# Bias sums and transposes regrouped at the start of a mixture-of-experts tail

**Profile.** One profiled execution on the slowest core, in us unless ns is written; L12 is line 12 of the kernel. 1 busy time (PEld: TensorE's weight loads), 2 busy tenths in 40 slices (PEclk: granted clock), 3 DMA queues, 4 the chain that ended last, 5 costly groups with the idle time before them and its releaser, 6 DMA issues.

```text
span 210.6 us, 3301 instructions
## 1 busy us (share of the span) xinstructions
PE 191.2 (91%) x1026; PEld 145.4 (69%) x1026; DVE 151.8 (72%) x504; ACT 67.6 (32%) x179; POOL 111.0 (53%) x153
## 2 busy tenths in 40 slices
PE   6999999999999999999999999889999979999500
PEld 2768788687777877867786786676787767778300
DVE  0547265988798798899979879979748204699970
ACT  2123212341523241442143245123231162566440
POOL 2345135313757565578277547557462750467673
PEclk9999999999999999999999999999999999999975
DMA  6999999983714824002292185290375189712211
GB/s 187 284 366 429 293 378 418 395 301 92 311 40 107 325 84 150 3 0 100 50 353 100 50 277 195 103 364 37 124 227 228 49 256 360 284 37 92 81 36 52
DMA packets 12153, 40.10 MB, mean 190 GB/s; under 512 B 1901, under 2 KB 5249, under 8 KB 10824
## 3 DMA queue, kind: packets, MB, share of 16 engines
q1 hardware_dynamic: 9520, 34.41, 46.0%
q0 software_dynamic: 2096, 5.05, 6.6%
q10 hardware_dynamic: 520, 0.44, 0.7%
HBM read 28.62 MB, written 12.62 MB: 196 GB/s over the span
## 4 chain that ended last, share of the span: by engine, by line
issue 27%; POOL 24%; PE 23%; DVE 12%; DMA 8%; ACT 2%; POOLq 1%; SPq 0%; DVEq 0%
DMA slot_rows<-disp,slot 5%; PE psW L936 4%; POOL zw L295 4%; POOL hb L269 3%; PE psTB L850 3%; POOL x_sb L299 3%; POOL slot_rows L314 3%; POOL disp L263 3%; POOL rstd_b L259 2%; POOL rstd_y L259 2%; DMA wx_sb<-in_wx 2%; PE psKV L906 2%; DMA arena<-slot_rows 2%; POOL nmb L290 1%; DVE stats_z L774 1%
## 5 line engine op out<-in xcount | busy, mean ns | idle before, releaser
L936 PE MATMUL psW<-ring 128*128 128x256 f32 x256 | 60.3, 381 | 0.0
L936 PEld LDWEIGHTS psW<-ring 128*128 128x128 f32 x256 | 47.6, 190 | 6.7 <-issue 0.9
L314 POOL DMA_INDIRECT slot_rows<-disp,slot x16 | 16.2, 1015 | 12.7 <-issue 5.1
L384 POOL DMA_INDIRECT out_x<-disp,arena x16 | 16.5, 1029 | 6.9 <-issue 5.7
L263 POOL TENSOR_TENSOR disp<-xres,rows 128x512 f32<-128x512 f32 x8 | 10.3, 1286 | 16.6 <-DVE o_sb L597 16.6
L850 PE MATMUL psTB<-arena,wc 128*128 128x256 f32 x64 | 15.6, 386 | 1.2 <-DVE xres L559 1.2
L913 PE MATMUL psP<-wo_sb,oT 128*128 128x264 f32 x64 | 16.0, 393 | 0.0
L906 PE MATMUL psKV<-win_sb,hd 128*128 128x512 f32 x32 | 15.1, 593 | 0.0
L913 PEld LDWEIGHTS psP<-wo_sb,oT 128*128 128x128 f32 x64 | 11.7, 190 | 3.2 <-issue 1.3
L850 PEld LDWEIGHTS psTB<-arena,wc 128*128 128x128 f32 x64 | 11.6, 190 | 3.2 <-issue 1.9
L404 ACT ACTIVATE x1T<-psTB 128x512 f32<-128x512 f32 x8 | 4.8, 597 | 27.2 <-PE psTB L850 27.2
(11 more groups left out here) (172 smaller groups left out, 421.7 us busy)
## 6 DMA issues: line engine op xcount, KB each, us to landing
ring<-in_w12in SPq DMA_DIRECT2D x8, 2048.0 KB, 9.0
slot_rows<-disp SPq DMA_DIRECT2D x8, 514.0 KB, 7.5
arena<-slot_rows SPq DMA_DIRECT2D x7, 514.0 KB, 7.6
out_x<-x_sb SPq DMA_DIRECT2D x8, 256.0 KB, 4.0
arena<-in_x_fm SPq DMA_DIRECT2D x1, 1024.0 KB, 9.3
x_sb<-in_x_tok SPq DMA_DIRECT2D x1, 1024.0 KB, 11.4
win_sb<-in_win SPq DMA_DIRECT2D x1, 640.0 KB, 7.1
rows<-in_rows SPq DMA_DIRECT2D x1, 640.0 KB, 8.3
```

Of the source, the lines that this page charges most:

```text
L314: pool.indirect_dma_start(out=xdisp, out_offset=bass.IndirectOffsetOnAxis(ap=slot[:, l, j:j + 1], axis=0), in_=disp[:, l * NJ + j, :], in_ ...
L384: pool.indirect_dma_start(out=out_rows, out_offset=bass.IndirectOffsetOnAxis(ap=slots_i[:, e, s, TOK:TOK + 1], axis=0), in_=zo[:, c:c + D] ...
L936: mm = pe.matmul(AC[:, c * D:(c + 1) * D], ring[:, e % 2, 0, t, c * P:(c + 1) * P], ring[:, e % 2, 1, t, :], start=(t == 0), stop=(t == 7))
```

**Old kernel.**

| | before |
|---|---|
| time, median of 3 | 212.79 us (212.75 to 214.68) |
| profiled execution, its own time | 212.31 us |
| profiled execution, span | 210.6 us |
| mean granted TensorE clock | 0.981 |
| TensorE matmul busy | 191.2 us (91%) |
| VectorE busy | 151.8 us (72%) |
| ScalarE busy | 67.6 us (32%) |
| GpSimd busy | 111.0 us (53%) |

**Computes.**

```python
h = jnp.einsum('ecd,edf->ecf', disp, w1) + b1[:, None, :]
y = (jnp.einsum('ecf,efd->ecd', h, w2) + b2[:, None, :]).reshape(E * cap, D)
out = jnp.where(keep[:, None], gate_val[:, None] * y[jnp.minimum(slot, E * cap - 1)], 0.0)
...
y2 = _ln(y1 + _moe(y1, wg, w1, b1, w2, b2), ln2_g, ln2_b)
```

**Modification.** Three moves in the program order; no work is added or dropped. The bias sums of the last expert (b12_sums(7), 16 matmul records) go from behind expert 0's product to a place ahead of expert 0's transposes, and VectorE's addition of them (b12_add(7)) from its first expert step to ahead of the tail. Expert 1's transposes go from behind expert 0's product to between the last two pairs of w12 units, so ahead of expert 0's product; the transposes of each later expert keep their place in the middle of the product before. On ScalarE the third copy of transposes (expert 2) goes behind the first square root.

```diff
-            for e in range(3):
-                xeT_copy(e)
-                if e == 0:
-                    w12_copy(E - 1)
+            xeT_copy(0)
+            w12_copy(E - 1)
+            xeT_copy(1)
             for e in range(E):
                 z_deviation(e)
+                if e == 0:
+                    xeT_copy(2)
                 z_norm(e)
...
+            b12_add(E - 1)
             dve.wait_ge(s_based, NJ)
             dve.wait_ge(s_scat, 16 * T)
             for e in range(E - 1):
...
                 if e >= 2:
                     expert_out(e - 1)
-                if e == 0:
-                    b12_add(E - 1)
...
             w12_units(E * 16 - UNITS[NJ + 1][2], E * 16 - LAST)
+            pe.wait_ge(s_pick, NJ)
+            b12_sums(E - 1)
             slots_transposed(0)
-            w12_units(E * 16 - LAST, E * 16)
+            w12_units(E * 16 - LAST, E * 16 - LAST // 2)
+            slots_transposed(1)
+            w12_units(E * 16 - LAST // 2, E * 16)
             for e in range(E):
                 pe.wait_ge(s_xeT, e + 1)
                 for s in range(2):
                     for c in range(2):
                         last = pe.matmul(ye_banks[e % 5][:, s * D:(s + 1) * D], xeT[:, e % 4, c, s * P:(s + 1) * P], w12[:, e, c, :],
                                          start=False, stop=(s == 1 and c == 1))
-                    if s == (e == 0) and e + 1 < E:
+                    if s == 0 and 1 <= e < E - 1:
                         slots_transposed(e + 1)
                 last.then_inc(s_yep, 1)
-                if e == 0:
-                    pe.wait_ge(s_pick, NJ)
-                    b12_sums(E - 1)
```

**Predicted.** Bound: a relay of expert rows landing, TensorE, VectorE's variance, ScalarE's root, with VectorE setting the pace from the second expert. 2.5 us lost, 1.4 regained: plus 1.1 us, 213.9 us, range 212.6 to 214.9.

**Effect.** New time over old: 1.0059, so slower.

The change took 213.80 us (median of 22 launches, 212.17 to 217.08) where the kernel before took 212.47 in the same series (22 launches, 211.40 to 214.68). The ratio is 1.0059, with a 95% interval of 1.0038 to 1.0081: about half a per cent slower. The medians are over all launches while a ratio leaves out the slowest, so the two need not give the same difference.

The account below looks back on a forecast made before the run.

Parts of the forecast that it names:

- The wait for the load: TensorE reaches expert 1's moved transposes at about 173.3 us, rows land at 175.4 at the earliest: some 2 us standing still.
- The end, 1.1 us later: End of the kernel: 2.5 us lost, 1.4 regained; expert 0's reciprocal near 180.8 us against 179.72; total 213.9 us.
- What was regained: Tail: bias sums leaving the queue gain up to 1.0 us; earlier first deviation, most of VectorE's 1.39 us wait; 1.4 regained.
- whatever shifts expert 0's reciprocal shifts the end: Tail: VectorE sets the pace from the second expert on, about 3.1 us an expert, so the reciprocal's shift reaches the end.
- The case of rows that come in time: Ahead of expert 0's product: if expert 1's rows came before TensorE asks, the kernel would gain about half a microsecond.
- The granted clock in the wait: New wait: clock falls, two TensorE expert steps of some 3.0 us take twice as long, about 217 us; over 1% slower 0.13.

**Why the prediction was right, and where its sizes were off.**

The main cause of the measured outcome, half a per cent slower in the first series: with the change TensorE asks for expert 1's rows ahead of expert 0's product, before they have landed, and all of the tail stands behind that wait. It stood still for 0.91, 1.28 and 1.45 us in three traces of the change. With the transposes alone put back the loss went (212.56 us against 212.64 for the kernel before, and 212.18 against 212.34 in a second series); with the change's program kept and expert 1's features loaded earlier it went too (211.95 us); with them loaded later the wait grew to 2.84 us and the time to 214.52 us.

The time was forecast as 213.9 us, half a per cent up, and the first series measured 213.80, a ratio of 1.0059 (1.0038 to 1.0081). The wait and the way it reaches the end were right; the landing of the rows was sized wrong, and the start of the launch was left out. Point by point:

- **The wait for the load.** It was forecast as some 2 us, from the shortest landing in the trace of before, 5.8 us behind its issue. This is the term that was mis-sized: the shortest landing of the seven loads, which is this one's in the change, was 4.6, 5.0 and 5.3 us in the three traces of the change, 5.1 in a second trace of the kernel before, and 5.3 and 6.3 in two traces of the kernel with the transposes put back. One trace was read as "at the earliest". TensorE did reach the new place when it was forecast to, 4.8 to 4.9 us behind the first load of expert rows, so the wait was 0.9 to 1.5 us.
- **The end, 1.1 us later.** This was forecast as 2.5 us lost and 1.4 regained. In the first pair of traces, counted from the first load of expert rows, expert 0's product ended 8.97 us in instead of 7.43, so 1.5 us were lost, and its reciprocal started 0.2 us later, so 1.3 were regained. By the traces the stretch from the first load of expert rows to the end grew from 42.1 us to 42.3, 42.7 and 42.9, so by 0.2 to 0.8 us. It follows the landing one to one. The closeness of 213.9 and 213.80 therefore owes something to chance. In the second series the change was 1.0016 of before (0.9994 to 1.0038), which is not clear of no change, and 0.76 us above it by the medians.
- **The start of the launch.** The prediction took everything ahead of the tail as fixed. It is not: the first load of expert rows was issued at 168.52 and 169.25 us in two traces of the unchanged kernel, and at 169.63, 170.84 and 168.47 in three of the change. In the profiled pair that is 1.1 of the 1.3 us, so that pair alone would have blamed the wrong stretch.
- **What was regained.** The first deviation did start as soon as its variance was there, and VectorE waited 0.36 us for it instead of 1.39. The bias sums did leave the space between the products of experts 0 and 1. But with these two moves alone no gain is shown (0.9989 of before, 0.9963 to 1.0015; again 0.9996, 0.9980 to 1.0013). The prediction's premise that whatever shifts expert 0's reciprocal shifts the end does not hold there: counted from the first load the reciprocal came some 1.4 us sooner in both traces of that kernel, the end only 0.1 to 0.4 us. VectorE then waited 1.05 and 1.34 us for expert 1's product, which waited 0.69 us for the copy of its transposes. That product needs the early transposes, and these need the rows.
- **The case of rows that come in time.** It was put at half a microsecond faster. With the features of expert 1 loaded earlier, the kernel took 211.95 us against 212.64, ratio 0.9973 (0.9940 to 1.0006): the size fits, though no gain is shown beyond the noise.
- **The granted clock in the wait.** The strongest way to clearly slower, a fall of the granted clock in the new wait that would give 217 us, is not in the traces. In the third trace of the change the stretch that holds the wait reads 1.00, so the 2.4 GHz level (a row of the view by windows: stretch, its us, busy us and instructions of TensorE, its weight loads, VectorE, ScalarE and GpSimd, granted clock, DMA share, GB/s):

```profile
170.00:175.00 5.00, 3.46 (x29) 2.00 (x28) 0.42 (x1) 2.59 (x4) 2.36 (x2) 1.00 0.99 283
```

  In the other two traces of the change the stretch that holds the wait reads 1.00 too, and in the first of them the products behind the wait kept their pace of 0.87 us for four records. Whether the clock falls there in some launches that were not traced stays open. Of the change's 34 timed launches 8 had a mean granted clock of 0.967 to 0.969 and took 214.8 to 217.1 us, while its traced ones had 0.976 to 0.981. In the series of the experiments none of 47 launches of the kernel before, and none of 22 with the transposes put back, was below 0.974; but neither was any of 13 launches of the two other kernels with the wait (the transposes moved alone, and expert 1's rows later). Without those 8 the medians of the change are 213.48 and 212.99 us, so 1.0 and 0.65 us above before.

Loading the features first works as these loads go through one hardware queue (q1 in the profile's list of queues), where what is issued ahead delays what follows. The Trainium skill, DMA: Bandwidth & Descriptors, section "Two DMAs through the same engine are not ordered", says that within one queue of one DMA engine descriptors start in order, though they are pipelined. The runs agree: with expert 2's 514 KB issued ahead, expert 1's rows came 7.61 us behind the first load, against 5.7 to 6.4.

What stays open: why the first of the seven loads landed anywhere from 4.6 to 6.3 us behind its issue, and how much of the gap between the two timed series (0.59% and 0.16%) comes from that, how much from the 8 launches with the lower granted clock, and how much from noise.

**What to carry to other kernels.**

An engine that works in program order turns a move "earlier" into a wait if the moved work's data come by DMA. Before work is moved ahead, set the landing of its data, in more than one trace, against the time at which the engine will reach it, and move the load with the work. A profiled pair is one launch each: split the difference at the first event that the change can touch before it is explained.

**What was not expected of the hardware.**

The first products of a launch ran at different rates in different launches of the same program. The first four records of line 964 took 1.22 us in one trace of the kernel before and 2.05 in the other, and 2.04, 2.04 and 1.68 in those of the change. What stands behind was shifted with it: between the second and the third trace of the change by 1.6 us at the first products of line 850 (8.47 and 6.86 us) and by 2.4 us at the first load of expert rows. Where the rest of the 2.4 us arose stays open. The granted clock reads 1.00 there in all of these traces, the 2.4 GHz level, so no row names the clock as the cause. The Trainium skill, TensorE: Matmul & The Clock Gate, Part 1, says that TensorE starts at 1.2 GHz and that the point at which it reaches 2.4 GHz varies with the launch. That the longer durations here come from this is not shown, as the granted clock reads 1.00 in them.
